# Second attention of a four-stage transformer block: inverse root on VectorE, normalising on ScalarE, queries mid-step

## The chip, the cores and the metric

The kernel runs on one core of one Trainium2 chip. The metric is the device time of one execution in microseconds (us); a kernel's time is the median of its runs.

## The reference

The input is 64 sequences of 128 tokens with 128 channels, and a context of 77 rows per sequence. Four residual blocks follow each other, each on a layer norm of `x`: a cross attention with 16 heads, a feed-forward with ternary weights, a second cross attention with one head, and a mixture of 8 experts with the 2 largest chosen for each token. The part that the change touches:

```python
def _layernorm(x, axis=-1, eps=1e-05):
    m = jnp.mean(x, axis=axis, keepdims=True)
    v = jnp.var(x, axis=axis, keepdims=True)
    return (x - m) / jnp.sqrt(v + eps)
...
    Q, K, V = input_1 @ Wq + bq, input_2 @ Wk + bk, input_2 @ Wv + bv
    scores = jnp.clip(jnp.einsum('bqd,bkd->bqk', Q, K) * scale, -100.0, 100.0)
    return jnp.einsum('bqk,bkd->bqd', jax.nn.softmax(scores, axis=-1), V)
...
    logits = jnp.einsum('bsd,ed->bse', x, w_router)
    top_vals, top_idx = jax.lax.top_k(logits, 2)
```

## The kernel before

The program has four stages in this order: `attention0`, `feed_forward0`, `attention1` (the second attention, with the router) and `experts`. `X` stays in SBUF. `attention1` sends every normalised row twice to an expert's region of a DRAM tensor `rows`; `experts` reads it back in tiles of 256 rows, after a block end at which all engines meet.

`attention1` works on G = 16 groups of GB = 4 sequences. One step `g` (0 to 19) serves five groups at once, each at another age: queries, keys and values of group g; scores, clip and exponential of g-1; the weighted sum, the residual add and the second norm's statistics of g-2; the second norm, the logits and the two experts of g-3; ranks, places and dispatches of g-4. `over_steps` writes the same step function out for each engine; each engine keeps its own fixed order, and semaphores join them. Most tiles have one buffer only. `hold` is a wait followed by an instruction that increments a semaphore (`passed`); a plain `wait_ge` has none.

The orders inside one step, with lines:

- TensorE: scores (L1595), ranks (L1602, L1604), transposes of the probabilities (L1613), keys (L1620), weighted sum Y (L1629), transposes of the second norm into `psQ` (L1637) and of the first norm into `psX` (L1644), logits (L1654) interleaved with values (L1659), the value bias as a one-row matmul (L1662), queries (L1669).
- VectorE: clip (L1356), places, maximum (L1361), fill, picked places, second normalise (L1399), slot cast (L1466), first normalise (L1348), 1/denominator (L1366), residual add (L1370), statistics (L1376), logits out of PSUM (L1405), aggregate (L1381), 8 largest (L1410), their indices (L1415), the batch statistics `measure` in steps 0 to 3 (L1329, L1332), moments (L1340, L1341), index cast (L1420), then after ScalarE's exponential of the gap: gate and marks.
- ScalarE: copies of probabilities (L1529), keys (L1534), exponentials (L1543), `xn2T` (L1549), `xnT` (L1554), values (L1559), queries (L1564), gap exponential (L1567), two row copies (L1574).
- GpSimd: in `step`, six of the eight indirect DMAs of a group (L1286), then `veps2` (L1305) and `rstd2` by a power (L1307), then the last two DMAs. For the first norm, `norm` does the same over batches of 2 or 4 groups (L1294, L1296) in the first steps.
- SyncE loads the context and stores `X`. At the end VectorE works out the table of tiles (`work_out`, 37 small dependent operations) and SyncE sends it through DRAM.

## Time and profile before

| | us |
|---|---|
| median of 3 runs | 1038.94 |
| lowest, highest run | 1034.32, 1054.48 |
| the profiled execution | 1048.8 |
| its span, first to last instruction | 1047.0 |

| stage, from the timeline | us from the start |
|---|---|
| second attention, its first VectorE operation | 502.6 |
| first row dispatch | 556.4 |
| last row dispatch begins | 745.6 |
| TensorE's first instruction of `experts` | 749.9 |

| engine | busy, share of the span |
|---|---|
| TensorE matmul | 939.2 us, 90% |
| VectorE | 672.8 us, 64% |
| GpSimd | 619.8 us, 59% |
| ScalarE | 546.9 us, 52% |

The busy shares are means over four stages that have different limits. The granted clock says how fast TensorE was allowed to run: 1.00 is 2.4 GHz, 0.50 is 1.2 GHz, and a mean in between mixes the two. The profiled execution took 9.9 us more than the median of the runs.

### The profile page before, as it was taken

To read this page: it belongs to the slowest core of one execution; us is meant where nothing else is said; L and a number is where in the kernel's file an instruction comes from. 1 tells how busy PE (TensorE), PEld (TensorE's weight loads), DVE (VectorE), ACT (ScalarE), POOL (GpSimd) and SP (SyncE) were. 2 spreads that over 40 slices of the span, in tenths; PEclk is the share of its full clock that TensorE was granted. 3 is DMA by queue.
4 is the path that set the end of the run, shared out by engine and by line. 5 is a ranking of instruction groups with operands and counts; after the bars stand their busy time and mean duration, and the time that the engine had idled before them with its cause. 6 is when DMAs were issued, how large, how long until landed. Compare 5 with 4: busy or idle time off the path is not lost. (4 is left out here: it accounts for less than half of the span.)

```text
span 1047.0 us, 23958 instructions
## 1 busy us (share of the span) xinstructions
PE 939.2 (90%) x6348; PEld 828.3 (79%) x6348; DVE 672.8 (64%) x2310; ACT 546.9 (52%) x1116; POOL 619.8 (59%) x495
## 2 busy tenths in 40 slices
PE   5899999999999997999798889884499999999991
PEld 3889999999999996999456656563399999999991
DVE  3968888888888886775667667665334444444441
ACT  2556666666666653555235445442155555555550
POOL 4635444555444435442136767677568888888875
PEclk9789999999999999999768778765699999999996
DMA  6444445454444414000112222221345555555542
GB/s 210 122 110 117 112 125 148 125 147 129 112 124 127 120 39 182 0 0 2 62 36 70 78 75 75 73 76 55 97 55 70 71 71 71 71 71 71 69 63 27
DMA packets 105130, 90.52 MB, mean 86 GB/s; under 512 B 11425, under 2 KB 97442, under 8 KB 104930
## 3 DMA queue, kind: packets, MB, share of 16 engines
q1 hardware_dynamic: 80002, 71.43, 24.9%
q0 software_dynamic: 24960, 18.11, 12.9%
q10 hardware_dynamic: 128, 0.53, 0.1%
q8 instruction: 15, 0.25, 0.1%
q14 instruction: 25, 0.20, 0.1%
HBM read 54.44 MB, written 37.85 MB: 88 GB/s over the span
## 5 line engine op out<-in xcount | busy, mean ns | idle before, releaser
L1772 POOL DMA_INDIRECT out<-d_y,d_numbers x144 | 226.5, 1573 | 62.2 <-issue 32.1
L349 POOL TENSOR_TENSOR a_kbd<-a_kfour,par 128x1232 fp32r<-128x1232 f32 x64 | 143.3, 2270 | 62.8 <-DMA a_kfour<-k_parts 57.0
L738 PEld LDWEIGHTS a_psO<-a_vx,a_probsT 128*128 128x128 f32 x1280 | 158.7, 197 | 16.4 <-issue 11.6
L738 PE MATMUL a_psO<-a_vx,a_probsT 128*128 128x72 f32 x1280 | 163.5, 276 | 5.8 <-DVE a_o L467 5.8
L1838 ACT ACTIVATE d_hT<-d_psU,d_w 128x256 f32<-128x256 f32 x288 | 130.5, 474 | 66.6 <-PE d_psU L1878 62.3
L1887 PEld LDWEIGHTS d_psY<-d_w,d_hT 128*128 128x128 f32 x1152 | 150.9, 192 | 7.3
L1286 POOL DMA_INDIRECT rows<-c_drow,c_slot x128 | 124.7, 974 | 52.4 <-issue 34.8
L1887 PE MATMUL d_psY<-d_w,d_hT 128*128 128x128 f32 x1152 | 151.5, 275 | 0.0
L1878 PE MATMUL d_psU<-d_xT,d_w 128*128 128x256 f32 x576 | 149.8, 383 | 0.9 <-ACT d_xT L1832 0.9
L598 ACT ACTIVATE a_probs<-a_shifted 128x616 f32<-128x616 f32 x128 | 91.3, 714 | 47.0 <-DVE a_shifted L455 46.6
L451 DVE TENSOR_REDUCE a_most<-a_psS 128x8 f32<-128x616 f32 x128 | 101.3, 791 | 18.4 <-PE a_psS L713 18.2
L1878 PEld LDWEIGHTS d_psU<-d_xT,d_w 128*128 128x128 f32 x576 | 99.4, 192 | 9.6 <-ACT d_xT L1832 1.7
L455 DVE TENSOR_TENSOR a_shifted<-a_psS,a_most 128x616 f32<-128x616 f32 x128 | 102.4, 800 | 6.5
L1802 DVE TENSOR_TENSOR d_yb<-d_psY,d_w 128x256 f32<-128x256 f32 x72 | 30.6, 425 | 113.8 <-PE d_psY L1887 113.8
L606 ACT COPY a_probsT<-a_psT 128x640 f32<-128x640 f32 x128 | 87.4, 683 | 24.4 <-PE a_psT L723 24.1
L723 PE MATMUL a_psT<-par,a_probs 128*128 128x128 f32 x640 | 93.7, 278 | 0.2
L1794 DVE COPY d_w<-W 128x1156 f32 x72 | 56.9, 791 | 40.6 <-issue 40.6
L723 PEld LDWEIGHTS a_psT<-par,a_probs 128*128 128x128 f32 x640 | 79.5, 143 | 1.4 <-issue 0.7
L713 PE MATMUL a_psS<-a_kbd,a_qfour 128*128 128x308 f32 x256 | 72.8, 367 | 7.3 <-DMA a_qfour<-q_parts 3.6
L334 POOL TENSOR_TENSOR a_veps<-a_mv,epsilons 128x4 f32<-128x4 f32 x16 | 3.2, 201 | 117.8 <-DVE a_mv L408 117.8
L1009 PEld LDWEIGHTS b_psY<-par,b_hT 128*128 128x128 f32 x512 | 66.5, 191 | 5.4
L1009 PE MATMUL b_psY<-par,b_hT 128*128 128x128 f32 x512 | 66.9, 274 | 0.0
(219 smaller groups left out, 1628.2 us busy)
## 6 DMA issues: line engine op xcount, KB each, us to landing
a_qfour<-q_parts SPq DMA_DIRECT2D x128, 128.0 KB, 2.8
a_kfour<-k_parts SPq DMA_DIRECT2D x64, 154.0 KB, 3.2
d_xt<-rows SPq DMA_DIRECT2D x72, 130.0 KB, 2.3
W<-weights SPq DMA_DIRECT2D x8, 578.0 KB, 8.1
X<-x_in SPq DMA_DIRECT2D x16, 256.0 KB, 3.2
q_parts<-a_qh SPq DMA_DIRECT2D x16, 256.0 KB, 3.5
q_parts<-a_ql SPq DMA_DIRECT2D x16, 256.0 KB, 2.9
out<-X SPq DMA_DIRECT2D x16, 256.0 KB
```

The lines of the kernel that those rows point to most:

```text
L349: nc.gpsimd.tensor_tensor(kbd[p][:, b].rearrange("p j (h k) -> p j h k", k=KEYS), k4[:, :, b * KEYS:(b + 1) * KEYS].unsqueeze(2).to_broadc ...
L451: nc.vector.tensor_reduce(most[u % 2][:], scores, AX_X, ALU.max).then_inc(max_done, 1)
L455: nc.vector.tensor_tensor(shifted[u % 2][:].rearrange("p (a h k) -> p a h k", a=2, k=KEYS), scores, most[u % 2][:].rearrange("p (a h) -> p ...
L598: nc.scalar.activation(probs[u % 2][:, 0:HH * KEYS], shifted[u % 2][:], ACT.Exp, scale=SCALE).then_inc(exp_done, 1)
L723: last = nc.tensor.transpose(psT[:, c * 128:(c + 1) * 128], probs[u % 2][:, c * 128:(c + 1) * 128], P("ident"))
L738: last = mm(psO[:, half * 128:half * 128 + VALUES], probsT[u % 2][:, c * 128:(c + 1) * 128], vx[p][:, c, 2 * b + half, 0:VALUES], start=c ...
L1009: last = mm(psY[p][:, b * D:(b + 1) * D], hT[p][:, c, b * S:(b + 1) * S], P("W2T")[:, c * D:(c + 1) * D], start=c == 0, stop=c == FC - 1)
L1286: nc.gpsimd.indirect_dma_start(rows, bass.IndirectOffsetOnAxis(ap=slot[p][:, j, b:b + 1], axis=0), drow[p][j][:, b, :], None).then_inc(sen ...
L1772: nc.gpsimd.indirect_dma_start(out, bass.IndirectOffsetOnAxis(ap=numbers[k][:, j:j + 1].bitcast(U32), axis=0), y[k][:, j, :], None, comput ...
L1838: nc.scalar.activation(hT[k % 2][:, c, :], psU[c][:, 0:TT], ACT.Gelu, bias=w[k][:, 2 * FF + c:2 * FF + c + 1]).then_inc(gelu_done, 1)
L1878: mm(psU[c][:, 0:TT], w[(k + ahead) % 4][:, c * 128:(c + 1) * 128], xT[(k + ahead) % 2][:], start=True, stop=True).then_inc(up_done, 1)
L1887: done = mm(psY[k % 2][:, j * D:(j + 1) * D], hT[k % 2][:, c, j * 128:(j + 1) * 128], w[k][:, FF + c * D:FF + (c + 1) * D], start=c == 0, ...
```

## The change

All of it lies in `attention1`; the other three stages stay as they are.

- The inverse root of variance plus epsilon, before two GpSimd operations, becomes 13 VectorE operations (`inverse_root`): add epsilon, an integer shift and a subtraction for the first guess, a factor of -0.5, and three Newton iterations of three operations. Each operation after the first is behind a `hold` on the one before. For the first norm all 13 run in a row in `measure`; for the second norm they are spread over the step (`second_root`), in pieces 0-2, 3-4, 5-6, 7, 8, 9 and 10-12.
- GpSimd keeps only the eight indirect DMAs of a group.
- Both normalises (four operations of 128x128 each) go from VectorE to ScalarE, as scale times x plus offset. VectorE makes the offset (`second_offset`; in `keep_moments`). The second normalise is the first thing in a ScalarE step; the first normalise, of group g+1, comes late in step g.
- Values: the bias matmul goes; VectorE adds the bias as it takes the values out of PSUM (`keep_values`), where ScalarE copied them.
- `measure` and `keep_moments` run one step earlier than before; `measure(1)` runs ahead of step 0.
- VectorE finds the maximum directly behind the clip. Gate goes to the end of the step, behind the offset.
- TensorE's order is now: scores, transposes of the first norm, of the probabilities, keys, ranks, queries, transposes of the second norm (into `psX`), Y, logits, values. ScalarE's order: second normalise, `xnT`, probabilities, keys, queries, `xn2T`, exponentials, first normalise of g+1, gap exponential, row copies.

The diff, cut to its core:

```diff
-                        for b in range(3):
+                        for b in range(GB):
                             dispatch(g - 4, p, b)
-                    if live(g, 2):
...
-                        dispatch(g - 4, p, 3)
-                    if type(g) is int and g + 1 < len(batches):
-                        norm(g + 1)
-                norm(0)
                 over_steps(pool, step, left=2)
...
+                def inverse_root(k, tiles, variance, out, done, before):
+
+                    w, minus_half, product, halved = tiles
+                    if k:
+                        hold(dve, done, before + k, passed)
+                    v = nc.vector
+                    if k == 0:
+                        op = v.tensor_scalar(w, variance, EPS, None, ALU.add)
+                    elif k == 1:
+                        op = v.tensor_scalar(halved, w.bitcast(I32), 1, None, ALU.logical_shift_right)
+                    elif k == 2:
+                        op = v.tensor_scalar(out.bitcast(I32), halved, -1, GUESS, ALU.mult, ALU.add)
+                    elif k == 3:
+                        op = v.tensor_scalar(minus_half, w, -0.5, None, ALU.mult)
+                    elif k % 3 == 1:
+                        op = v.tensor_tensor(product, out, out, ALU.mult)
+                    elif k % 3 == 2:
+                        op = v.tensor_tensor(product, product, minus_half, ALU.mult)
+                    else:
+                        op = v.scalar_tensor_tensor(out, product, 1.5, out, ALU.add, ALU.mult)
+                    op.then_inc(done, 1)
...
+                    for op in range(ROOT):
+                        inverse_root(op, [t[:, at:end] for t in (shifted, minus_half, product, halved)],
+                                     mv[:, at:end, 1], rstd[:, at:end], root_done, ROOT * k)
...
+                    if 0 in ops:
+                        hold(dve, aggr2_done, GB * g + GB, passed)
+                        if later(g, 1):
+                            hold(dve, xn2_done, GB * g, passed)
+                    for op in ops:
+                        inverse_root(op, [t[:] for t in (shifted2, minus_half2, product2, halved2)],
+                                     mv2[:, :, 1], rstd2[:], root2_done, ROOT * g)
...
+                    nc.vector.scalar_tensor_tensor(moments[p][:, :, 0], mv[:, bass.ds(g * GB, GB), 0], -1.0,
+                                                   rstd[:, bass.ds(g * GB, GB)], ALU.mult, ALU.mult).then_inc(moments_done, 1)
...
+                    if later(g, 2):
+                        dve.wait_ge(y_done, g - 1)
+                    nc.vector.tensor_tensor(v[p][:].rearrange("k (b d) -> k b d", d=D),
+                                            psV[:].rearrange("k (b d) -> k b d", d=D),
+                                            P("bv1")[0:KEYS, :].unsqueeze(1).to_broadcast([KEYS, GB, D]),
+                                            ALU.add).then_inc(v_kept, 1)
...
+                    hold(dve, root2_done, ROOT * g + ROOT, passed)
+                    nc.vector.scalar_tensor_tensor(offset2[:], mv2[:, :, 0], -1.0, rstd2[:], ALU.mult, ALU.mult
+                                                   ).then_inc(offset2_done, 1)
...
                     if first:
                         clip(g - 1)
+                        find_max(g - 1)
...
-                    if old:
-                        second_normalise(g - 3)
-                    if oldest:
                         as_slots(g - 4, p)
-                    if live(g, 0):
-                        normalise(g, p)
...
-                    if type(g) is int and g + 1 < len(batches):
-                        measure(g + 1)
+                    if middle:
+                        second_root(g - 2, range(0, 3))
                     if old:
                         their_experts(g - 3)
-                    if new:
-                        keep_moments(g + 1, 1 - p)
+                    if middle:
+                        second_root(g - 2, range(3, 5))
+                    if live(g, 0):
+                        keep_values(g, p)
+                    if middle:
+                        second_root(g - 2, range(5, 7))
+                    if type(g) is int and g + 2 < len(batches):
+                        measure(g + 2)
                     if old:
                         as_floats(g - 3)
+                    if live(g, -2):
+                        keep_moments(g + 2, p)
+                    if middle:
+                        second_root(g - 2, range(7, 8))
+                    if old:
+                        mark(g - 3, 1 - p)
+                    if middle:
+                        second_root(g - 2, range(8, 9))
+                    if old:
+                        set_numbers(g - 3, 1 - p, reused)
+                    if middle:
+                        second_root(g - 2, range(9, 10))
+                    if old:
+                        choose(g - 3, 1 - p)
+                    if middle:
+                        second_root(g - 2, range(10, ROOT))
+                        second_offset(g - 2)
+                    if old:
                         dve.wait_ge(egap_done, g - 2)
                         nc.vector.tensor_scalar(egap1[:], egap[:], 1.0, None, ALU.add).then_inc(egap1_done, 1)
-                        mark(g - 3, 1 - p)
-                        set_numbers(g - 3, 1 - p, reused)
                         gate(g - 3, 1 - p)
-                        choose(g - 3, 1 - p)
 
                 measure(0)
                 keep_moments(0, 0)
+                keep_moments(1, 1)
+                measure(1)
...
+                def second_normalise(g):
+                    act.wait_ge(offset2_done, g + 1)
+                    if later(g, 1):
+                        act.wait_ge(x2T_done, g)
+                        act.wait_ge(row_copied, 2 * g)
+                    for b in range(GB):
+                        nc.scalar.activation(xn2[:, b, :], xg(g, b), ACT.Identity, bias=offset2[:, b:b + 1],
+                                             scale=rstd2[:, b:b + 1]).then_inc(xn2_done, 1)
+
...
+                    if live(g, 3):
+                        second_normalise(g - 3)
+                    if live(g, 0):
+                        act.wait_ge(xT_done, g + 1)
+                        if later(g, 1):
+                            act.wait_ge(q_done, g)
+                        nc.scalar.copy(xnT[:], psX[:]).then_inc(xT_kept, 1)
...
+                    if live(g, 0):
+                        act.wait_ge(q_done, g + 1)
+                        if later(g, 1):
+                            act.wait_ge(s_done, g)
+                        nc.scalar.activation(qT[:], psQ[:], ACT.Identity, bias=bq[:], scale=SCALE).then_inc(q_kept, 1)
+                    if live(g, 3):
+                        act.wait_ge(x2T_done, g - 2)
+                        if later(g, 4):
+                            act.wait_ge(l_done, g - 3)
+                        nc.scalar.copy(xn2T[:], psX[:]).then_inc(x2T_kept, 1)
                     if live(g, 1):
...
+                    if live(g, -1):
+                        normalise(g + 1, 1 - p)
...
+                    if live(g, 0):
+                        pe.wait_ge(xn_done, GB * g + GB)
+                        if live(g, 4):
+                            pe.wait_ge(x2T_kept, g - 3)
+                        for b in range(GB):
+                            done = nc.tensor.transpose(psX[:, b * S:(b + 1) * S], xn[:, b, :], P("ident"))
+                        done.then_inc(xT_done, 1)
+                    if live(g, 2):
+                        pe.wait_ge(exp_done, GB * (g - 1))
+                        if later(g, 3):
+                            pe.wait_ge(pT_kept, g - 2)
+                        for b in range(GB):
+                            done = nc.tensor.transpose(psP[:, b * S:(b + 1) * S], probs[:, b, :], P("ident"))
+                        done.then_inc(pT_done, 1)
+                    if live(g, 0):
+
+                        pe.wait_ge(ctx_in[p], 16 * (h + 1) if h is not None else 16 * (g // 2 + 1))
+                        if later(g, 1):
+                            pe.wait_ge(k_kept, g)
+                        mm(psK[:, 0:GB * KEYS], P("Wk1"), ctx[:, p], start=True, stop=True).then_inc(k_done, 1)
+                    if type(g) is int and g == 0:
+                        keep_clock(psL, 5)
                     if live(g, 4):
...
+                    if live(g, 0):
+                        pe.wait_ge(xT_kept, g + 1)
+                        if later(g, 1):
+                            pe.wait_ge(q_kept, g)
+                        mm(psQ[:], P("Wq1"), xnT[:], start=True, stop=True).then_inc(q_done, 1)
+                    if live(g, 3):
+                        pe.wait_ge(xn2_done, GB * (g - 2))
                         for b in range(GB):
-                            done = nc.tensor.transpose(psP[:, b * S:(b + 1) * S], probs[:, b, :], P("ident"))
-                        done.then_inc(pT_done, 1)
...
                     if live(g, 0):
-                        mm(psV[:].rearrange("k (b d) -> k b d", d=D), P("ones")[0:1, 0:KEYS],
-                           P("bv1")[0:1, :].unsqueeze(1).to_broadcast([1, GB, D]), start=False, stop=True,
-                           skip_group_check=True).then_inc(v_done, 1)
-                    if live(g, 0):
-                        pe.wait_ge(xT_kept, g + 1)
                         if later(g, 1):
-                            pe.wait_ge(q_kept, g)
-                        mm(psQ[:], P("Wq1"), xnT[:], start=True, stop=True).then_inc(q_done, 1)
+                            pe.wait_ge(v_kept, g)
+                        for b in range(GB):
...
-                        mm(psQ[:], P("Wq1"), xnT[:], start=True, stop=True).then_inc(q_done, 1)
+                            pe.wait_ge(v_kept, g)
+                        for b in range(GB):
+                            done = mm(psV[:, b * D:(b + 1) * D], ctx[:, p, b, :], P("Wv1"), start=True, stop=True)
+                        done.then_inc(v_done, 1)
```

## Rows read from the trace of the kernel before

**Rows 1.** Page, part 5: the row dispatches (count, busy us, mean ns, idle before)
```profile
L1286 POOL DMA_INDIRECT rows<-c_drow,c_slot x128 | 124.7, 974 | 52.4 <-issue 34.8
```

**Rows 2.** Windows of the second attention: engines, PEclk, DMA share, GB/s
```profile
594.00:636.00 42.00, 36.37 (x176) 23.93 (x175) 27.88 (x188) 20.06 (x56) 30.14 (x34) 0.75 0.27 80
636.00:658.80 22.80, 20.50 (x123) 14.72 (x123) 17.66 (x113) 11.98 (x35) 17.94 (x21) 0.86 0.29 82
658.80:693.00 34.20, 30.13 (x147) 21.82 (x146) 22.49 (x137) 15.43 (x46) 24.89 (x28) 0.70 0.26 74
```

**Rows 3.** GpSimd timeline, one step: start us, us, what, [idle before <-releaser]
```profile
575.55 0.21 POOL L1305 TENSOR_TENSOR c_veps<-c_mv,epsilons 128x4 f32<-128x4 f32 x1
575.84 1.04 POOL L1307 TENSOR_TENSOR c_rstd<-c_veps,halves 128x4 f32<-128x4 f32 x1
577.08 1.03 POOL L1286 DMA_INDIRECT rows<-c_drow,c_slot  x1 [0.20 <-issue]
...
587.01 0.22 POOL L1305 TENSOR_TENSOR c_veps<-c_mv,epsilons 128x4 f32<-128x4 f32 x1
```

**Rows 4.** VectorE timeline: first, thirteenth and last of 16 slot casts
```profile
555.27 0.16 DVE L1466 CAST c_slot<-c_slotf 128x8 uint32<-128x8 f32 x1
...
701.09 0.17 DVE L1466 CAST c_slot<-c_slotf 128x8 uint32<-128x8 f32 x1
...
731.38 0.17 DVE L1466 CAST c_slot<-c_slotf 128x8 uint32<-128x8 f32 x1
```

**Rows 5.** VectorE timeline: one steady step
```profile
652.05 1.13 DVE L1370 SCALAR_TENSOR_TENSOR X<-c_psY,c_rden,X 128x128 f32 x4 [0.17 <-DVE c_rden L1366]
653.33 0.87 DVE L1376 BATCH_NORM_STATS2 c_stats<-X 128x6 f32 x4
...
654.64 0.34 DVE L1410 MAX8 c_top<-c_logits 128x8 f32<-128x8 f32 x4
655.13 0.09 DVE L1415 MATCH_VALUE_LOAD c_topi<-c_top,c_logits 128x8 f32 x1
...
655.90 0.17 DVE L1420 CAST c_topf<-c_topi 128x32 f32<-128x32 uint32 x1
```

**Rows 6.** VectorE timeline: two dependent small operations of the tile table
```profile
739.33 0.15 DVE L1122 CAST t_beforei<-t_before 128x1 int32<-128x1 f32 x1
739.52 0.15 DVE L1124 TENSOR_SCALAR t_beforei<-t_beforei 128x1 int32<-128x1 int32 x1
```

**Rows 7.** VectorE timeline: an add out of PSUM in the feed-forward before
```profile
501.41 0.69 DVE L950 TENSOR_TENSOR X<-X,b_psY 128x512 f32<-128x512 f32 x1 [3.04 <-PE b_psY L1009]
```

**Rows 8.** ScalarE timeline: first attention normalises; a copy in the steady step
```profile
99.19 1.66 ACT L564 ACTIVATE a_xn<-X,a_offset,a_rstd 128x128 f32 x4
...
652.62 0.59 ACT L1554 COPY c_xnT<-c_psX 128x512 f32<-128x512 f32 x1 [0.53 <-PE c_psX L1644]
```

**Rows 9.** TensorE timeline: loop members at the upper clock, then the lower
```profile
649.67 1.15 PE L1629 MATMUL c_psY<-c_v,c_probsT 77*128 77x128 f32 x8
...
650.74 0.66 PE L1637 MATMUL c_psQ<-par,c_xn 128*128 128x128 f32 x4
...
655.13 1.13 PE L1669 MATMUL c_psQ<-c_xnT,par 128*128 128x512 f32 x2
...
547.86 2.07 PE L1669 MATMUL c_psQ<-c_xnT,par 128*128 128x512 f32 x2
...
554.69 2.00 PE L1629 MATMUL c_psY<-c_v,c_probsT 77*128 77x128 f32 x8
```

**Rows 10.** Timeline of the first steps: statistics, and the wait for the root
```profile
507.30 0.17 DVE L1340 COPY c_moments<-c_mv 128x4 f32<-128x4 f32 x1 [2.04 <-POOL c_rstd L1296]
...
508.60 3.19 DVE L1329 BATCH_NORM_STATS2 c_stats<-X 128x6 f32<-128x128 f32 x16
...
511.82 1.17 DVE L1332 BATCH_NORM_AGGREGATE c_mv<-c_stats 128x2 f32<-128x6 f32 x16
```

**Rows 11.** GpSimd timeline: the last dispatch
```profile
745.61 0.96 POOL L1286 DMA_INDIRECT rows<-c_drow,c_slot  x1 [0.31 <-issue]
```

More of the change, by code:

```diff
@@ L1185, in attention1 @@
         mv2 = sb("c_mv2", [128, GB, 2])
-        veps2 = sb("c_veps2", [128, GB])
+        shifted2 = sb("c_shifted2", [128, GB])
+        minus_half2 = sb("c_minus_half2", [128, GB])
+        product2 = sb("c_product2", [128, GB])
+        halved2 = sb("c_halved2", [128, GB], I32)
+        root_done = sem("c_root_done")
+        root2_done = sem("c_root2_done")
         rstd2 = sb("c_rstd2", [128, GB])
+        offset2 = sb("c_offset2", [128, GB])
+        offset2_done = sem("c_offset2_done")
         drow = [[sb(f"c_drow{p}{j}", [128, GB, ROW]) for j in range(2)] for p in range(2)]
@@ L1341, in keep_moments, with keep_values @@
                     nc.vector.tensor_copy(moments[p][:, :, 1], rstd[:, bass.ds(g * GB, GB)]).then_inc(moments_done, 1)
-                def normalise(g, p):
-                    dve.wait_ge(moments_done, 2 * g + 2)
-                    if later(g, 1):
-                        dve.wait_ge(xT_done, g)
-                    for b in range(GB):
-                        nc.vector.tensor_scalar(xn[:, b, :], xg(g, b), moments[p][:, b, 0:1], moments[p][:, b, 1:2],
-                                                ALU.subtract, ALU.mult).then_inc(xn_done, 1)
+                def keep_values(g, p):
+                    dve.wait_ge(v_done, g + 1)
+                    if later(g, 2):
[4 more added lines that the diff above has]
+                                            ALU.add).then_inc(v_kept, 1)
@@ L1574, in step @@
                             nc.scalar.copy(drow[1 - p][j][:, :, 0:D], xn2[:]).then_inc(row_copied, 1)
-                over_steps(act, step, first=6)
+                normalise(0, 0)
+                over_steps(act, step, first=6, left=2)
                 pad(act, range(E // 2, E))
@@ L1622, in step @@
                         keep_clock(psL, 5)
+                    if live(g, 4):
+                        pe.wait_ge(chosen_done, g - 3)
+                        pe.wait_ge(l_kept, g - 3)
+                        many = chosen[p]
+                        mm(psR[:, 0:(GB + 1) * E], earlier[:], many[:], start=True, stop=False, skip_group_check=True)
+                        for b in range(GB):
+                            done = mm(psR[:, (b + 1) * E:(GB + 1) * E].rearrange("p (b e) -> p b e", e=E), onesb[:],
+                                      many[:, b:b + 1, :].to_broadcast([128, GB - b, E]), start=False,
+                                      stop=b == GB - 1, skip_group_check=True)
+                        done.then_inc(rank_done, 1)
+                    if live(g, 0):
+                        pe.wait_ge(xT_kept, g + 1)
+                        if later(g, 1):
+                            pe.wait_ge(q_kept, g)
[3 more added lines that the diff above has]
+                        for b in range(GB):
+                            done = nc.tensor.transpose(psX[:, b * S:(b + 1) * S], xn2[:, b, :], P("ident"))
+                        done.then_inc(x2T_done, 1)
                     if live(g, 2):
```

98 lines of the change are left out of this document (19 added, 79 removed).

## The prediction

> **What bounds the kernel now.** I read first the page's costliest groups, then the windows over the second attention, then the timelines of GpSimd and VectorE over single steps. The page shows the eight indirect DMAs per group as 128 dispatches of 974 ns, with an issue gap of about 0.3 us between two [rows 1]: 1.27 us each, 10.1 us for a group's eight. The windows show the granted clock at a mean of about 0.76 [rows 2]. It has two levels, 1.2 and 2.4 GHz, so TensorE stands at the lower one for (1 - 0.76)/0.5 = 48% of this stretch. GpSimd's timeline shows one step from `veps2` to `veps2`: 587.01 - 575.55 = 11.46 us without a gap, of which 577.08 - 575.55 = 1.53 us are the root and the rest the eight DMAs [rows 3]. So at the upper clock GpSimd sets the step. The slot casts give the true pace: from group 0 to group 12 there are 701.09 - 555.27 = 145.8 us, 12.15 us for each of 12 steps [rows 4]; the 0.7 us above GpSimd's 11.46 are steps that TensorE stretches at the lower clock.
>
> **What is removed.** GpSimd's 1.53 us a step. If nothing else held the step, it would be 10.1 us. VectorE loses eight normalises, ScalarE a copy of values, TensorE the bias matmul. What matters is which loop is late next.
>
> **The new loop, step by step.** ScalarE's step begins with the second normalise, which needs `offset2`, the last link of VectorE's previous step. Behind it on ScalarE stand `xnT`, probabilities, keys, queries, `xn2T`, exponentials. `xnT` releases the queries on TensorE; behind these stand the transposes and Y. Y releases VectorE's residual add, and only behind this add come the statistics, all 13 root operations and the next `offset2`. So once a step the work runs VectorE, ScalarE, TensorE, VectorE, one after the other.
>
> VectorE's part, from the start of the residual add. From the timeline of a steady step: the largest of the logits begin 654.64 - 652.05 = 2.59 us later and the index search 3.08 us later [rows 5]. What does a root operation cost? Behind a `hold` the next operation starts 0.15 us after the end of the one before: 653.33 against 652.05 + 1.13, and 655.13 against 654.64 + 0.34 [rows 5]. Behind a plain wait it is 0.04: 739.52 against 739.33 + 0.15 [rows 6]. Small operations last 0.16 here. All roots are behind `hold`, so a dependent one follows 0.31 us after its predecessor; the other bound is 0.20, as behind the plain wait. I take 0.31, since the row has the same construct. One that is satisfied already takes about 0.08, as small operations side by side. Then: root 0 at 2.89, 1 at 3.20, 2 at 3.51, index search and gap (0.62) from 3.59, root 3 at 4.21, root 4 at 4.52, `keep_values` from 4.60. For this the nearest row is an add out of PSUM of the same width, 0.69 us to its end [rows 7], some 0.62 to the next start; the lower bound is 0.5 and the upper 0.7. Root 5 at 5.23, root 6 at 5.54, index cast, moments, root 7 at 5.85, marks (two operations), root 8 at 6.20, numbers, root 9 at 6.42, chosen, then 10, 11 and 12 in a row at 6.73, 7.04 and 7.35, the offset at 7.66, done at 7.83. `keep_values` waits for the values, TensorE's last work in the step; they follow Y by some 2 us and are needed after 4.6, so they are hidden, at the lower clock too.
>
> ScalarE's part: four activations of exactly this form took 1.66 us in the first attention, and a copy of 128x512 takes 0.59 [rows 8]. With hand-overs 2.2 us. The copy of probabilities runs beside the queries.
>
> TensorE's part: queries 1.13, transposes 0.66, Y 1.15 at the upper clock; less their overlap 2.55 us. At the lower clock queries take 2.07 and Y 2.00 [rows 9], with the transposes about 2.15 us more in all.
>
> Loop: 7.83 + 2.2 + 2.55 = 12.6 us at the upper clock, 14.75 at the lower. While ScalarE and TensorE work, VectorE does gate, clip, maximum, places and the slot cast, about 3 us, and then stands idle for 1.8 us. VectorE's own work is thus near 11 us a step, so even a loop without a gap would be hardly shorter than GpSimd's 11.46. With the lower level for 48% of the time as now, the step is 12.6 + 0.48 x 2.15 = 13.65 us. Against 12.15 this is +1.5 us, for 12 steps +18 us.
>
> The Trainium skill ("VectorE: DVE Perf Modes", the section on the trn2 errata) says that an SBUF operation pays a fixed cost per instruction, so that many small tiles are dear, which speaks against 13 operations on four columns. By its formula, 58 cycles plus the elements at 0.96 GHz, one would be about 0.065 us, an estimate, and the 0.31 would be 0.21; the trace's 0.16 for such an operation decides.
>
> **The start.** Before, the wait for GpSimd's root in the first batch is 2.04 us [rows 10]. After, 13 operations in a row take 12 x 0.31 + 0.16 = 3.9 us, in five batches, on VectorE itself. The statistics of 16 sequences take 3.19 us and their aggregates 1.17 [rows 10], so `measure` of such a batch goes from 4.4 to 8.3 us. In series on VectorE from 503: batch 0 with 6.2, moments 0.4, batch 1 with 8.3, values 0.65, batch 2 with 8.3, moments, clip and maximum 1.2, values 0.65, batch 3 with 8.3, moments, clip and maximum 1.2: the residual add of group 0 at 538.2. From it to `offset2` 7.8, less the router's work of 1.7 that isn't there yet, plus batch 4 (8 sequences) with 6.1, plus 1.5 as roots 7 to 12 have nothing between them: 552. One more loop (4.8 + 7.8, 0.7 for the clock), then gate, clip, maximum and places of 2.4 us: the first slot cast at 567.6 against 555.27. That is +12 us. With 0.20 between dependents it is +6.
>
> **The end.** The last slot cast and the last dispatch are 745.61 - 731.38 = 14.2 us apart [rows 4, 11], as GpSimd is 5 us behind there. After the change it is on time but for 2 us, since the last steps, without queries, take 10.5 us in the loop (7.0 on VectorE, 3.5 before it) and the very last about 8. So 2 + 7 x 1.27 + 0.3 = 11.2: -3 us. The three last slot distances sum to 30.3 now and about 30 then.
>
> **Sum.** +12 + 18 - 3 = +27 us. The profiled execution took 1048.8 us; it would be 1076. It stands 9.9 us above the median of 1038.94, so the forecast for the median is 1066 us.
>
> **Rivals.**
> - *GpSimd stays the bound* (faster). Were the loop under 10.1 us, the step would be that: 12 x (10.1 - 12.15) = -25, with the end -28, 1011 us. For it speaks the gapless row of dispatches; against it VectorE's 11 us of work. It decides only if the loop loses 2.5 us of my 12.6. Chance 0.12.
> - *Dependents cost 0.20* (no change). Eight dependent links in a loop save 0.9: 11.7 + 1.0 for the clock = 12.7, +7 for twelve steps, +6 for the start, -3: 1049 us. For it speaks the plain wait, against it the two `hold` gaps. Chance 0.18.
> - *Small operations stream.* Were the semaphores free, a dependent would follow after 0.08: eight links save 1.8, the loop is 10.8 + 1.0, -4; the five long roots save 14 us, which takes the start to -2; with the end 1030 us. Rows of 0.04 and 0.15 after an end speak against it. Chance 0.08. The Trainium skill ("VectorE: DVE Perf Modes", the section on the drain) states that semaphores between chained operations cost nothing extra; by that rule this case would come.
> - *The clock stays low.* A longer step with less matmul work keeps TensorE less busy; where the step has no queries, at the end, it is least busy. Then the step is 14.75: +31, in all +40, 1079 us. Chance 0.12.
>
> The Trainium skill ("TensorE: Matmul & The Clock Gate", Part 1) says that the default state is throttled and activity releases it; it would raise the last case's chance, while the trace before shows both levels under one load.
>
> **How the numbers follow.** My forecast, 1066 us, has 0.50; the rivals share the other half. A measurement of this kernel tells changes from about 2%, that is 21 us, from none: under 1018 is faster, over 1060 slower. The forecast's own range is 1052 to 1081; four fifths of it and the low clock give slower 0.52; the rest of it, the two rivals of short links give same 0.36; GpSimd as the bound gives faster 0.12. The range 1030 to 1082 leaves out GpSimd's case and little else.
>
> **What would show it.** GpSimd gaps of over 2 us before a group's first dispatch, each ended by the slot cast; the residual add waiting for Y in each step; roots 0.31 us apart; 1.66 us for a normalise on ScalarE right behind `offset2`; the first slot cast near 567. The prediction is wrong if dispatches follow each other without a gap, if the slot casts are under 12.15 us apart, or if the roots run closer than 0.2 us.

## The result, and the profile after

The median went from 1039.68 us (4 runs, 1034.32 to 1054.48) to 1106.88 us (4 runs, 1102.78 to 1110.94). The ratio is 1.064, with a 95% interval from 1.0591 to 1.069: clearly slower. The profiled execution took 1110.94 us with a span of 1109.2, against 1048.8 and 1047.0 before. Its 62 us more are what follows below; they are told apart by the slot casts, as before.

VectorE timeline of the changed kernel, first, thirteenth and last slot cast (start us, us, what); they answer to [rows 4]:

```profile
573.61 0.17 DVE L1497 CAST c_slot<-c_slotf 128x8 uint32<-128x8 f32 x1
...
761.73 0.17 DVE L1497 CAST c_slot<-c_slotf 128x8 uint32<-128x8 f32 x1
...
793.93 0.17 DVE L1497 CAST c_slot<-c_slotf 128x8 uint32<-128x8 f32 x1
```

The second attention begins on VectorE at 506.00 (502.63 before), the last dispatch at 808.11 (745.61) and TensorE's first instruction of `experts` at 812.29 (749.93). So the stages add up:

| stretch, profiled executions | before | after | difference | forecast |
|---|---|---|---|---|
| ahead of the stage (not changed) | 502.6 | 506.0 | +3.4 | 0 |
| stage's begin to first slot cast | 52.6 | 67.6 | +15.0 | +12 |
| 12 steps, first to thirteenth slot cast | 145.8 (12.15 each) | 188.1 (15.68 each) | +42.3 | +18 |
| thirteenth to last slot cast | 30.3 | 32.2 | +1.9 | 0 |
| last slot cast to last dispatch | 14.2 | 14.2 | 0 | -3 |
| last dispatch to the span's end | 301.4 | 301.1 | -0.3 | 0 |

Two thirds of the miss lie in the steps: 24.3 of 35 us. This is one of them now, on VectorE (the same columns, idle time before and its releaser in brackets); [rows 5] was this stretch before:

```profile
640.35 1.13 DVE L1403 SCALAR_TENSOR_TENSOR X<-c_psY,c_rden,X 128x128 f32 x4 [3.76 <-PE c_psY L1709]
641.62 0.88 DVE L1409 BATCH_NORM_STATS2 c_stats<-X 128x6 f32 x4
...
643.48 0.17 DVE L1326 TENSOR_SCALAR c_shifted<-c_mv 128x4 f32<-128x4 f32 x1
...
644.99 0.15 DVE L1332 TENSOR_SCALAR c_minus_half<-c_shifted 128x4 f32<-128x4 f32 x1
...
645.47 0.69 DVE L1379 TENSOR_TENSOR c_v<-c_psV,par 77x512 f32<-77x512 f32 x1
...
646.54 0.17 DVE L1451 CAST c_topf<-c_topi 128x32 f32<-128x32 uint32 x1
646.87 0.16 DVE L1370 SCALAR_TENSOR_TENSOR c_moments<-c_mv,c_rstd 128x4 f32 x1
...
647.13 0.16 DVE L1334 TENSOR_TENSOR c_product<-c_rstd 128x4 f32<-128x4 f32 x1
...
647.44 0.16 DVE L1336 TENSOR_TENSOR c_product<-c_product,c_minus_half 128x4 f32<-128x4 f32 x1
647.66 0.24 DVE L1425 COPY c_drow<-c_number 128x4 int32 x2
...
648.24 0.16 DVE L1334 TENSOR_TENSOR c_product<-c_rstd 128x4 f32<-128x4 f32 x1
648.55 0.16 DVE L1336 TENSOR_TENSOR c_product<-c_product,c_minus_half 128x4 f32<-128x4 f32 x1
648.86 0.16 DVE L1338 SCALAR_TENSOR_TENSOR c_rstd<-c_product,c_rstd 128x4 f32<-128x4 f32 x1
649.17 0.16 DVE L1431 SCALAR_TENSOR_TENSOR c_offset<-c_mv,c_rstd 128x4 f32<-128x4 f32 x1
...
656.59 1.13 DVE L1403 SCALAR_TENSOR_TENSOR X<-c_psY,c_rden,X 128x128 f32 x4 [4.76 <-PE c_psY L1709]
```

From the residual add to the offset's end it takes 649.33 - 640.35 = 8.98 us; the mean over the loops of the 12 steps is 8.77. The 12 are not alike: steps 6 to 13 are a counted loop in the program (`Fori`), steps 4, 5, 14 and 15 are written out. Step 5 has the same operations behind the same waits, and there the moments and the copy of the numbers follow closer:

```profile
598.46 0.17 DVE L1451 CAST c_topf<-c_topi 128x32 f32<-128x32 uint32 x1
598.55 0.15 DVE L1370 SCALAR_TENSOR_TENSOR c_moments<-c_mv,c_rstd 128x4 f32<-128x4 f32 x1
...
599.02 0.16 DVE L1336 TENSOR_TENSOR c_product<-c_product,c_minus_half 128x4 f32<-128x4 f32 x1
599.11 0.23 DVE L1425 COPY c_drow<-c_number 128x4 int32<-128x4 int32 x2
```

VectorE's part is 8.21 us in step 5 and 8.93 in the mean of the eight steps of the counted loop. Behind the 8.98 us of the step shown first, 7.26 us pass until the next residual add, which waits for Y in every step. ScalarE and TensorE fill the time, on their timelines:

```profile
649.55 1.65 ACT L1584 ACTIVATE c_xn<-X,c_offset,c_rstd 128x128 f32 x4 [3.22 <-DVE c_offset L1431]
651.10 0.56 ACT L1594 COPY c_xnT<-c_psX 128x512 f32<-128x512 f32 x1
...
573.62 1.19 PE L1697 MATMUL c_psQ<-c_xnT,par 128*128 128x512 f32 x2 [3.00 <-ACT c_xnT L1594]
588.38 2.08 PE L1697 MATMUL c_psQ<-c_xnT,par 128*128 128x512 f32 x2 [3.29 <-ACT c_xnT L1594]
...
651.71 2.08 PE L1697 MATMUL c_psQ<-c_xnT,par 128*128 128x512 f32 x2 [3.14 <-ACT c_xnT L1594]
653.58 1.06 PE L1701 MATMUL c_psX<-par,c_xn 128*128 128x128 f32 x4
654.43 1.91 PE L1709 MATMUL c_psY<-c_v,c_probsT 77*128 77x128 f32 x8
```

The normalise stands right behind the offset (0.2 us), `xnT` behind it, the queries behind `xnT`, Y behind the queries. The queries take 2.08 us, the lower clock's price of [rows 9], in 11 of the 12 steps; only the first, at 573.62, is fast. Before, they were slow in 4 of the 11 steps from 570 to 694. Transposes and Y are slow here too; in four of the steps Y is back at 1.3 to 1.4 us.

The granted clock by windows, for the changed kernel from slot cast to slot cast and for the one step's queries to Y (us; busy of TensorE, its weight loads, VectorE, ScalarE, GpSimd; PEclk; DMA share; GB/s):

```profile
651.70:656.40 4.70, 4.69 (x16) 3.55 (x17) 0.12 (x2) 3.26 (x11) 2.96 (x4) 0.50 0.09 28
573.60:761.70 188.10, 130.75 (x632) 108.57 (x633) 112.40 (x728) 99.58 (x284) 92.38 (x96) 0.67 0.20 59
```

A mean of 0.67 says that TensorE stood at 1.2 GHz for (1 - 0.67)/0.5 = 66% of the time. In the one step's window, which holds the loop's members, it is 0.50. VectorE is busy for 60% of this stretch, GpSimd for 49%.

Who waits, in the view of waits from 580 to 700 (us in all, times, longest):

```profile
POOL rows L1298 <- DVE c_slot L1497: 41.1, 7, 7.0
DVE X L1403 <- PE c_psY L1709: 30.3, 7, 4.8
...
PE c_psQ L1697 <- ACT c_xnT L1594: 25.7, 8, 3.3
ACT c_xn L1584 <- DVE c_offset L1431: 24.5, 8, 3.2
```

These four are the loop that was forecast, each engine waiting for the one before it. GpSimd has become a follower: in the page, 128 dispatches now have 196.5 us of idle time before them, against 52.4 in [rows 1].

```profile
L1298 POOL DMA_INDIRECT rows<-c_drow,c_slot x128 | 123.1, 962 | 196.5 <-DVE c_slot L1497 160.5
```

At the end it is again behind (GpSimd timeline): the group released at 786.2 loses 2.25 us inside, and the last one's eight start 0.3 us behind that group's eighth.

```profile
787.20 0.96 POOL L1298 DMA_INDIRECT rows<-c_drow,c_slot  x1 [3.19 <-DVE c_slot L1497]
790.40 0.96 POOL L1298 DMA_INDIRECT rows<-c_drow,c_slot  x1 [2.25 <-issue]
...
808.11 0.95 POOL L1298 DMA_INDIRECT rows<-c_drow,c_slot  x1 [0.30 <-issue]
```

### The profile page after: what moved, and what is told of

The parts are those of the page before. It is cut to its first block and busy times, and to the rows that moved or that the text cites. A ratio compares the mean times of both kernels' runs of the same rounds, so it can differ in the third digit from the quotient of the medians.

```text
span 1109.2 us, 24538 instructions
## 1 busy us (share of the span) xinstructions
PE 931.9 (84%) x6316; PEld 846.8 (76%) x6316; DVE 701.4 (63%) x2487; ACT 587.0 (53%) x1228; POOL 586.1 (53%) x453
## 5 line engine op out<-in xcount | busy, mean ns | idle before, releaser
L1828 POOL DMA_INDIRECT out<-d_y,d_numbers x144 | 227.0, 1577 | 61.3 <-issue 35.6
L1298 POOL DMA_INDIRECT rows<-c_drow,c_slot x128 | 123.1, 962 | 196.5 <-DVE c_slot L1497 160.5
L598 ACT ACTIVATE a_probs<-a_shifted 128x616 f32<-128x616 f32 x128 | 91.4, 714 | 48.9 <-DVE a_shifted L455 48.7
L1850 DVE COPY d_w<-W 128x1156 f32 x72 | 58.2, 808 | 40.1 <-issue 40.1
L1697 PE MATMUL c_psQ<-c_xnT,par 128*128 128x512 f32 x32 | 30.7, 1061 | 49.2 <-ACT c_xnT L1594 49.2
```

The lines of the kernel that those rows point to most:

```text
L598: nc.scalar.activation(probs[u % 2][:, 0:HH * KEYS], shifted[u % 2][:], ACT.Exp, scale=SCALE).then_inc(exp_done, 1)
L1298: nc.gpsimd.indirect_dma_start(rows, bass.IndirectOffsetOnAxis(ap=slot[p][:, j, b:b + 1], axis=0), drow[p][j][:, b, :], None).then_inc(sen ...
L1828: nc.gpsimd.indirect_dma_start(out, bass.IndirectOffsetOnAxis(ap=numbers[k][:, j:j + 1].bitcast(U32), axis=0), y[k][:, j, :], None, comput ...
```

## The experiments

In all tables "start" is the time from the stage's first VectorE operation to the first slot cast, and "step" the mean of 12 slot distances, both of the profiled execution. Medians are of the run's own executions; ratios are to the kernel before on the same chip (its median was 1041.5 to 1043.7 us in the three groups of runs).

**The place of the normalise and of Y.** On ScalarE the second normalise goes behind the four copies; on TensorE Y goes ahead of the second norm's transposes.

```diff
                 def step(g, p, h):
-                    if live(g, 3):
-                        second_normalise(g - 3)
                     if live(g, 0):
                         act.wait_ge(xT_done, g + 1)
...
                     if live(g, 3):
+                        second_normalise(g - 3)
                         act.wait_ge(x2T_done, g - 2)
```

> The changed kernel with two things moved: ScalarE's second normalise stands behind the copies of xnT, probabilities, keys and queries instead of ahead of them, and TensorE's Y ahead of the second norm's transposes. Nothing is added or left out. Theory 1 (the loop VectorE, ScalarE, TensorE, VectorE costs the time): the residual add no longer waits for Y, the step falls from 15.7 us to VectorE's own work of 11.4 to 12.4 us, the kernel to about 1060 us. Theory 2 (VectorE's longer queue and the lower clock cost it, whatever the order): the step stays at 15 us or more, the kernel over 1095 us.

1059.45 us, ratio 1.0141 (1.0056 to 1.0225), step 11.98 us. That is -3.70 us a step, with the same 13 operations and the same waits. TensorE and VectorE timelines of this kernel:

```profile
641.54 0.19 PE L1686 MATMUL c_psL<-c_chosen,c_earlier 128*128 128x40 bf16 x1 [2.03 <-DVE c_chosen L1462]
...
641.74 1.10 PE L1696 MATMUL c_psQ<-c_xnT,par 128*128 128x512 f32 x2
...
645.81 1.13 DVE L1403 SCALAR_TENSOR_TENSOR X<-c_psY,c_rden,X 128x128 f32 x4 [0.15 <-DVE c_rden L1399]
```

The queries follow the ranks with no idle time and last 1.10 us in every step; the residual add no longer waits for Y, only for its own 1/denominator. Now VectorE's own queue is nearly all of the step; besides, it waits 4.4 us from 580 to 700 for the logits. So the loop through ScalarE and TensorE, closed by the order of two queues, carries most of the loss: 47.4 of 67.2 us in the medians.

With the ScalarE half alone:

> The changed kernel with only ScalarE's half of e1_order: the second normalise stands behind the copies, TensorE's order stays queries, transposes, Y. Y still stands behind the transposes and these wait for the normalise, so the loop stays closed but loses the copy of xnT and the queries. Theory 1 (links of a closed loop add up): VectorE 8.9, hand-overs 0.5, normalise 1.65, transposes 0.66 and Y 1.15, with about 0.8 for the clock: step 13.4 to 13.9 us, kernel 1075 to 1083 us, half way to e1_order. Theory 2 (ScalarE's place in the order was all of it): the step is 12.0 us as in e1_order, 1060 us.

1082.92 us, ratio 1.0361 (1.0281 to 1.0441), step 14.00. The queries are at 1.10 us in all steps here too, yet the step keeps 2.02 of e1_order's gain back: Y still stands behind the transposes, and these behind the normalise and the offset. ScalarE's half gives -1.68, and TensorE's on top of it -2.02; TensorE's half alone was not built.

**The waits of the root.** Each root operation behind a plain wait in place of a `hold`.

```diff
                     if k:
-                        hold(dve, done, before + k, passed)
+                        dve.wait_ge(done, before + k)
```

> The changed kernel with a plain wait ahead of each root operation instead of a wait and an increment of the semaphore passed. Theory 1 (each dependent root costs 0.31 us by its hold): dependents follow at 0.20 us, the loop loses 8 times 0.11, the first batches 60 times 0.11, in all 18 to 22 us: about 1087 us. Theory 2 (the increment is free and the latency is that of the wait): spacing stays 0.31, 1107 us.

1068.81 us, ratio 1.0259 (1.0183 to 1.0336), start 58.2, step 13.60. That is 38 us off the changed kernel's median. VectorE's and TensorE's timelines:

```profile
637.65 0.16 DVE L1334 TENSOR_TENSOR c_product<-c_rstd 128x4 f32<-128x4 f32 x1
637.85 0.16 DVE L1336 TENSOR_TENSOR c_product<-c_product,c_minus_half 128x4 f32<-128x4 f32 x1
638.04 0.16 DVE L1338 SCALAR_TENSOR_TENSOR c_rstd<-c_product,c_rstd 128x4 f32<-128x4 f32 x1
...
598.82 2.08 PE L1697 MATMUL c_psQ<-c_xnT,par 128*128 128x512 f32 x2 [2.84 <-ACT c_xnT L1594]
...
640.98 1.13 PE L1697 MATMUL c_psQ<-c_xnT,par 128*128 128x512 f32 x2 [2.90 <-ACT c_xnT L1594]
```

Dependent operations follow each other after 0.20 us. VectorE's part of the loop (630.97 to 638.52 here) is 7.60 us in the mean of the 12 steps, 1.17 below the changed kernel's, but the step fell by 2.08. The other 0.9 lie in ScalarE's and TensorE's part, 6.0 us instead of 6.9. The queries are slow in 2 of 12 steps instead of 11; 0.95 us less in nine steps is 0.71 a step. So the saving nearly doubled, which the expectation, about 1087 us, did not have. Why the clock was back is not settled by this run (last section). At the start, five batches of 12 links at 0.11 and two loops give 6.6 + 2.2 = 8.8 us; 9.4 were measured.

**One iteration less.** 10 operations in place of 13 in each root.

```diff
-ROOT = 13
+ROOT = 10
```

> The changed kernel with two Newton iterations instead of three (10 operations, not 13), which leaves out the last refinement of the root. Theory 1 (each dependent root behind a hold is 0.31 us of the loop): step 15.7 - 0.9 = 14.8 us, five batches less 0.93 each: 1107 - 13 - 4.7 = about 1089 us. Theory 2 (an operation costs its issue alone): 1103 us.

1083.9 us, ratio 1.0402 (1.0312 to 1.0492), start 60.6, step 14.37. Three links of 0.31 are 0.93 us; the step lost 1.31. The start lost 7.0, for 5 x 0.93 in the batches and 2 x 0.93 in two loops, 6.5 in all. The kernel leaves out the last refinement of the root.

**The clock.** Ten filler matmuls on TensorE ahead of the ranks.

```diff
                     if live(g, 4):
+                        if live(g, 0):
+                            pe.wait_ge(q_kept, g)
+                        keep_clock(psQ, 10)
                         pe.wait_ge(chosen_done, g - 3)
```

> The changed kernel with ten matmuls of 128x512 on W1r into the queries' bank, behind the keys and ahead of the ranks, where TensorE stands idle for some 4 us waiting for VectorE's chosen experts. They only keep TensorE busy; their result is overwritten. Theory 1 (the lower clock stretches queries, transposes and Y inside the loop by 2.15 us for two thirds of the time): the granted clock goes over 0.95 in the second attention, the step falls by 1.4 us or more, the kernel to about 1087 us. Theory 2 (the clock only falls where TensorE has slack): no gain, or a loss if the filler delays the ranks; 1105 us or more.

1099.62 us, ratio 1.0549 (1.0471 to 1.0627), step 14.85. The step fell by 0.83 only, where 1.4 or more was expected. TensorE's timeline shows why:

```profile
632.04 1.12 PE L1700 MATMUL c_psQ<-c_xnT,par 128*128 128x512 f32 x2 [1.94 <-ACT c_xnT L1594]
...
646.03 2.08 PE L1700 MATMUL c_psQ<-c_xnT,par 128*128 128x512 f32 x2 [3.17 <-ACT c_xnT L1594]
```

Every other step is fast, in turn with a slow one, over the nine steps from 616 to 735. The filler raised the mean clock from 0.70 to 0.80 in 580 to 700 (over 0.95 was expected), but it ends before the ranks, and idle time of 1.0 to 3.2 us in front of the queries stayed. So this run shows the clock's price (half of the steps fast, 0.83 of the 2.15 us that all would give), and that a mean of 0.80 does not make the loop's members fast.

**The first norm's root back on GpSimd.** All batches ahead of its steps, the second norm as in the changed kernel.

```diff
+                for k in range(len(batches)):
+                    norm(k)
                 over_steps(pool, step, left=2)
```

> The changed kernel with the inverse roots of the first norm (five batches) back on GpSimd as an add and a power, all ahead of its first dispatch; the second norm's roots stay on VectorE. Theory 1 (the 13 roots in a row in each batch hold VectorE in the first steps): five times 3.9 us leave VectorE's queue, some of it comes back as waiting for the power (2 us for the first batch), the first slot cast comes 12 to 18 us sooner (at 556 to 562 us), the kernel takes about 1092 us. Theory 2 (the start is late by the new loop): the first slot cast moves by under 4 us, 1104 us.

1097.71 us, ratio 1.054 (1.0457 to 1.0622), start 53.4, step 15.76. The start is 14.3 us shorter, back at before's 52.6 but for 0.7, and the step is untouched. The median fell by 9.2 only. The profiled execution fell by 20.7, of which 7.5 lie ahead of the stage, where the two kernels are the same; the start counted from the stage's begin is free of that. Some 5 us between 14.3 and 9.2 stay open; the runs of the two kernels spread over 8 and 11.

**The normalise back on VectorE**, behind the places as before; TensorE's order as in the changed kernel.

```diff
+                    if old:
+                        second_normalise(g - 3)
+                    if oldest:
                         as_slots(g - 4, p)
...
-                        second_offset(g - 2)
```

> The changed kernel with the second normalise back on VectorE, behind the places of the group before; the rest as changed. The copy of xnT and the queries no longer stand behind it, VectorE gets 1.1 us. Theory 1 (the loop is what costs, wherever the normalise runs): VectorE 8.7, gate to places 2.2, normalise 1.1, transposes and Y 1.8, clock 0.7: step 14.4 us, kernel about 1089 us. Theory 2 (VectorE's sum of work bounds, so more work on it costs): the step is over 15.7 us, kernel over 1107 us.

1091.58 us, ratio 1.0461 (1.0389 to 1.0533), step 14.53. The queries are at 1.10 us in all steps, and the step is 1.15 shorter, not 3.7. In the waits from 580 to 700 the loop is there without ScalarE:

```profile
PE c_psX L1693 <- DVE c_xn L1432: 24.9, 8, 3.5
...
DVE X L1403 <- PE c_psY L1701: 20.8, 8, 3.0
```

As with f4_scalar_order, Y stands behind transposes that wait for the end of the root. Which engine normalises matters less than what is queued behind it: f4_scalar_order, which frees the same queue and leaves the normalise on ScalarE, has a step of 14.00 us, 0.53 shorter still.

**The kernel before with only the second norm's root on VectorE.** Normalises on VectorE, before's order on all engines, GpSimd keeps the first norm and dispatches.

```diff
                         hold(pool, slot_done, g - 3, passed)
-                        for b in range(3):
+                        for b in range(GB):
                             dispatch(g - 4, p, b)
...
+                    if middle:
+                        second_root(g - 2, range(5, ROOT))
```

> The kernel before with one part of the change alone: the second norm's root as 13 VectorE operations behind holds (0-2 behind the largest, 3-4 behind the index search, 5-12 behind the index cast), GpSimd's step only dispatches; normalises, orders, values and the first norm's roots stay as before. Theory 1 (VectorE has no room for the roots): GpSimd's 1.5 us leave the step, VectorE gets 3.7 us, of which its wait for the gap exponential hides 1.0 to 1.9; step 12 to 12.6 us, kernel 1038 to 1050 us, GpSimd idle ahead of each group. Theory 2 (relieving GpSimd pays by itself): step under 11.3 us, kernel about 1025 us.

1070.42 us, ratio 1.0261 (1.017 to 1.0353), start 52.6 as before, step 13.81. Slower than expected: 12.15 became 13.81. VectorE's and GpSimd's timelines:

```profile
635.35 0.16 DVE L1341 TENSOR_TENSOR c_product<-c_product,c_minus_half 128x4 f32<-128x4 f32 x1
635.66 0.16 DVE L1343 SCALAR_TENSOR_TENSOR c_rstd<-c_product,c_rstd 128x4 f32<-128x4 f32 x1 [0.15 <-DVE c_product L1341]
...
642.29 0.87 DVE L1399 SCALAR_TENSOR_TENSOR X<-c_psY,c_rden,X 128x128 f32 x3 [0.16 <-DVE c_rden L1395]
...
641.79 0.96 POOL L1292 DMA_INDIRECT rows<-c_drow,c_slot  x1 [4.34 <-DVE c_slot L1495]
```

From the residual add at 628.41 to the next at 642.29 VectorE has 13.88 us and no gap over 0.6: its queue with the 13 operations is the step. Before, the step from 652.05 [rows 5] had two longer waits on VectorE:

```profile
657.11 0.17 DVE L1508 TENSOR_SCALAR c_egap<-c_egap 128x4 f32<-128x4 f32 x1 [1.04 <-ACT c_egap L1567]
...
660.92 1.13 DVE L1399 TENSOR_SCALAR c_xn<-X,c_mv,c_rstd 128x128 f32 x4 [1.22 <-POOL c_rstd L1307]
```

They are 2.3 us, and 13 short links are 4.0 us at 0.31. The 1.7 us that find no room there fit what the step grew by (1.66). So taking 1.53 us off GpSimd alone makes the kernel slower.

**Both repairs together**, then with the first norm on GpSimd, then with queries and Y ahead of the ranks on TensorE.

```diff
-                    if live(g, 4):
-                        pe.wait_ge(chosen_done, g - 3)
...
                         done.then_inc(y_done, 1)
+                    if live(g, 4):
+                        pe.wait_ge(chosen_done, g - 3)
```

> The order of e1_order and the plain waits of e3_plain_waits together. Both shorten other parts of the same loop, so if the loop is what bounds, the gains do not add in full inside it: with Y off the loop VectorE's own queue of about 11.9 us a step bounds, and plain waits take 1.4 us of it and 14 us of the start: step 10.5 us, near GpSimd's 10.2, kernel 1059 - 14 x 1.4 - 14 = about 1026 us. If instead both removed the same wait, no more than the better of the two: 1055 to 1059 us.

> As e5_order_plain, with the first norm's roots back on GpSimd as in e2_first_gpsimd. The roots in a row now cost 2.5 us a batch on VectorE instead of 3.9, so the start gains 6 to 10 us: about 1018 us, faster than the kernel before. If the start is bound by the statistics and the new loop, no gain: 1026 us.

> As e6_order_plain_first, and TensorE's queries and Y stand ahead of the ranks, so that they do not wait for VectorE's chosen experts. If Y still ends behind 1/denominator in some steps at the lower clock, the step loses what is left of that wait, 0.3 to 0.6 us, 4 to 7 us in all: about 1012 us. If VectorE and GpSimd bound the step at 10.5 us, no change against e6_order_plain_first.

> e8_early_queries with two Newton iterations, the last refinement left out. Theory 1 (VectorE still sets its step of 10.55 us in part): it falls to GpSimd's 10.2 us, 1024 - 5 = about 1019 us. Theory 2 (GpSimd's eight dispatches bound already): no change, 1024 us.

| kernel | median us | ratio, interval | start | step |
|---|---|---|---|---|
| e5_order_plain (order and plain waits) | 1039.67 | 0.9959, 0.992 to 0.9997 | 54.9 | 11.24 |
| e6_order_plain_first (also first norm on GpSimd) | 1030.2 | 0.9882, 0.9805 to 0.9959 | 48.7 | 11.15 |
| e8_early_queries (also queries and Y early) | 1024.45 | 0.9811, 0.9733 to 0.989 | 49.5 | 10.55 |
| f2_best_two_iterations (also ROOT = 10) | 1019.46 | 0.979, 0.971 to 0.9869 | 48.6 | 10.46 |

The first row removes the whole loss: the change without its two faults stands 0.4% below the kernel before, which at 2% is the same, and so is the second row. The last two rows reach 2% with part of their intervals only. The first three are slower than expected (1026, 1018 and about 1012 us), the third only because it stands on the second: its own gain of 5.8 us lies within the expected 4 to 7. In e5_order_plain a step of 10.5 us was expected; from 580 to 700 its VectorE waits 8.5 us, in ten pieces, for the logits, which TensorE makes behind Y and the second norm's transposes. In e8_early_queries that wait is 1.6 us. In e8_early_queries GpSimd's timeline is nearly closed, so the step of 10.55 is close to its 10.1:

```profile
629.62 0.95 POOL L1298 DMA_INDIRECT rows<-c_drow,c_slot  x1 [0.30 <-issue]
631.44 0.96 POOL L1298 DMA_INDIRECT rows<-c_drow,c_slot  x1 [0.86 <-DVE c_slot L1503]
```

There the iteration less is worth 0.09 us a step, where it was worth 1.31 in the changed kernel: the root hardly sets the step any more.

## Why the prediction was wrong in size and right in direction

- **The loop.** Shown. The four waits, the normalise 0.2 us behind the offset at 1.65 us, roots 0.31 apart behind a `hold`, GpSimd's gaps of 4.5 to 7.0 us in the 12 steps, each ended by the slot cast, `keep_values` without a wait: all as forecast. e1_order opens the loop and f4_scalar_order shortens it, and the time comes back.
- **First term missed: VectorE's part, forecast 7.83, measured 8.77 us (+0.94 a step, 11 us).** The step that failed is the price of what stands between the roots, "one that is satisfied already takes about 0.08". In the loop from 640.35 root 0 stands 3.13 us behind the residual add (forecast 2.89), root 5 at 5.73 (5.23), root 7 at 6.78 (5.85), root 10 at 7.89 (6.73), the offset at 8.82 (7.66). The links in a row are on time (0.31). What the rows show in place of 0.08:
  - A `hold` whose wait has long been met costs up to 0.12 us. The change puts a second one ahead of the second norm's aggregate, which starts 0.34 to 0.36 us behind the copy of the logits; in f3_normalise_on_vector, without it, 0.22 to 0.24. Root 7 starts 0.18 us behind the copy of the moments in the counted loop, with e3_plain_waits' plain wait 0.07. It is no fixed price: root 3, behind such a `hold` too, starts 0.06 behind the gap.
  - The forecast puts root 9 0.22 us behind root 8, on which it depends, against its own 0.31.
  - In the eight steps of the counted loop the moments start 0.30 to 0.35 us behind the index cast and the copy of the numbers 0.21 to 0.23 behind root 8. Both stand behind plain waits. In step 5 it is 0.09 each. Were all 12 steps as short as step 5, 0.38 of the 0.94 would be left. That the counted loop itself is the cause is not shown; no run wrote those steps out.

  With plain waits at the roots the part is 7.60 us. The Trainium skill ("VectorE: DVE Perf Modes", the section on the drain) says that a semaphore after each operation costs nothing extra in a chain. No run here tests that, as every root keeps its own semaphore in all of them. What cost 0.11 us for each dependent link is the extra incrementing instruction of the `hold`.
- **Second term missed: the clock, forecast 1.03 a step, measured about 2.1 (+1.1 a step, 13 us).** The loop's ScalarE and TensorE part was 4.75 us at the upper level, 6.9 at the lower, and both ends were right: the mean measured is 15.68 - 8.77 = 6.91. The failing step is "with the lower level for 48% of the time as now". The change itself puts TensorE to idle twice a step, up to 4.1 us for `chosen` (under 1 us in half of the steps) and about 3.2 for `xnT`, and the loop's members come right behind the second. Their level was 0.50 while the stretch's mean was 0.67. The rival "the clock stays low" had this price right and got 0.12. The Trainium skill ("TensorE: Matmul & The Clock Gate", the section on HAM oscillation) tells of a kernel in which a wait in each pass of the loop makes every pass start at the lower clock; the queries' 2.08 us in 11 of 12 steps agree. e3_plain_waits also waits there, 1.9 to 3.0 us, and its queries are slow in 2 of 12 steps only.
- **The start, forecast +12, measured +15.0.** Group 0's residual add came 36.3 us behind the stage's begin (forecast 35.6), its offset 13.6 later (13.8), then the one full loop and the places took 17.7 where 15.6 were forecast, which fits the same two terms once more. e2_first_gpsimd confirms that the roots of the first norm are this stretch.
- **The end, forecast -3, measured 0.** The last groups' slots did not leave GpSimd time to catch up: the last two slot casts are under 8 us apart, less than its 10.1 for eight, and 2.25 us are lost inside the group before. "On time but for 2 us" was wrong by 3.
- **The rest.** The median moved by 67.2, the profiled execution by 62.1, since the profiled execution before stood 9 us above its median and the one after 4.
- **The rivals of short links** had the plain wait's 0.20 right: e3_plain_waits is that case built, except that there the order's loop stays. GpSimd came near to being the bound only once both faults were gone (e8_early_queries). VectorE's own work, forecast near 11 us, is 11.98 in e1_order.

Sum of the misses in the profiled execution: 3.4 ahead of the stage, 3.0 at the start, 24.3 in the steps, 1.9 and 3.0 at the end, less 0.3: 35.3 of the 62.1 - 27 = 35.1 us.

## What to carry to other kernels

Before work moves off the busiest engine, follow the loop that the new place closes, add up the time once around it, and then ask of each queue what stands behind the moved operation without needing it: here two reorderings were worth 3.7 of 15.7 us a step, and taking the normalise itself back 1.15. Price matmuls in such a loop by the clock behind their own idle time, not by a stretch's mean. A satisfied `hold` is not always free among operations of 0.16 us, and a saving in a loop that idles TensorE can come back twice, once as time and once as clock.

## What was not expected of the hardware

- A `hold` (a wait, then an instruction that increments a semaphore) costs 0.15 us between dependent 128x4 operations of VectorE and a plain wait 0.04. A satisfied `hold` costs between nothing (root 3) and 0.12 us (the aggregate, against f3_normalise_on_vector).
- The same VectorE operations behind the same waits took 8.21 us in a written-out step and 8.93 in the steps of a counted loop.
- The idle time directly ahead of the queries does not alone decide their clock. Behind 2.8 to 3.0 us they were fast in most steps of e3_plain_waits; in f1_two_iterations they were slow or mixed in most steps behind 2.0 to 2.3. Without idle time there (e1_order, f4_scalar_order, f3_normalise_on_vector) they were always fast, at 1.10 us, but in the kernel before, also without it, they were slow in 4 of 11 steps. The idle time further ahead, for `chosen`, goes with it in part: in e3_plain_waits it is 2.7 us in the two slow steps and at most 1.1 in the other ten; in f1_two_iterations it is 1.7 to 4.1 ahead of most queries at 2.08 us, but 0.55 ahead of one. No run varied it alone.
- With a filler the steps alternate strictly over nine steps: where the queries take 2.08 us there are 3.0 to 3.2 us of idle time directly ahead of them, where they take 1.13 us 1.2 to 2.7. That the one kind of step brings about the other is a reading of these rows, which no run tested.
